# Main attention: both query chunks weighed at once, and the score matmuls placed between the maximum matmuls

**Trace summary.** One profiled execution on the slowest core, in us unless ns is written; L12 is line 12 of the kernel. 1 busy time (PEld: TensorE's weight loads), 2 busy tenths in 40 slices (PEclk: granted clock), 3 DMA queues, 4 the chain that ended last, 5 costly groups with the idle time before them and its releaser, 6 DMA issues. The chain is left out here.

```text
span 3739.7 us, 45951 instructions
## 1 busy us (share of the span) xinstructions
PE 3065.9 (82%) x15226; PEld 1873.4 (50%) x15227; DVE 2505.6 (67%) x3858; ACT 1527.6 (41%) x1799; POOL 986.3 (26%) x564
## 2 busy tenths in 40 slices
PE   7804888755999995898799899895999999989887
PEld 4503777655989994123222232222556556555554
DVE  5567666555666663876676667762787877777775
ACT  2100111122444442155455455563555556555453
POOL 1200566512544543010011011001232323223230
PEclk9955899857999997699999899997999999999999
DMA  3100333351222224302321430301000001101001
GB/s 117 68 30 6 92 81 81 50 183 61 48 68 65 57 33 80 64 25 35 66 45 19 71 56 5 59 9 45 15 32 32 32 31 43 41 21 54 31 18 54
DMA packets 117578, 189.14 MB, mean 51 GB/s; under 512 B 31261, under 2 KB 81458, under 8 KB 110992
## 3 DMA queue, kind: packets, MB, share of 16 engines
q1 hardware_dynamic: 90672, 152.53, 15.9%
q0 software_dynamic: 26752, 34.64, 5.8%
HBM read 124.52 MB, written 60.95 MB: 50 GB/s over the span
## 5 line engine op out<-in xcount | busy, mean ns | idle before, releaser
L2015 DVE TENSOR_REDUCE main_neg_max_half<-main_test 128x1 f32<-128x512 f32 x1024 | 652.4, 686 | 235.8 <-PE main_test L1838 222.4
L1945 ACT ACTIVATE main_probs<-main_score 128x1024 f32<-128x1024 f32 x512 | 501.2, 1023 | 436.3 <-PE main_score L1853 435.7
L1838 PE MATMUL main_test<-main_k_stack,main_q_stack 96*128 96x512 bf16 x1024 | 386.6, 410 | 113.6 <-DVE main_neg_max_half L2015 72.2
L2581 DVE TENSOR_REDUCE packed_neg_max_half<-packed_test 128x1 f32<-128x512 f32 x512 | 331.0, 682 | 156.1 <-PE packed_test L2350 155.7
L2473 ACT ACTIVATE packed_probs<-packed_score 128x1024 f32<-128x1024 f32 x256 | 262.5, 1025 | 422.9 <-PE packed_score L2361 404.6
L2656 DVE TENSOR_TENSOR packed_p_low<-packed_probs,packed_p_high 128x1024 fp32r<-128x1024 f32 x256 | 380.0, 1485 | 15.9 <-ACT packed_p_high L2475 8.4
L1838 PEld LDWEIGHTS main_test<-main_k_stack,main_q_stack 96*128 96x128 bf16 x1024 | 85.9, 98 | 520.8 <-DVE main_neg_max_half L2015 465.5
L1853 PE MATMUL main_score<-main_q_stack,main_k_stack 98*128 98x512 bf16 x1024 | 312.6, 389 | 20.0 <-ACT main_mod L1929 6.0
L1865 PE MATMUL main_acc<-main_probs,main_v 128*32 128x512 f32 x2048 | 279.7, 615 | 5.9 <-DVE main_context L2007 4.3
L2475 ACT ACTIVATE packed_p_high<-packed_score 128x1024 fp32r<-128x1024 f32 x256 | 260.6, 1018 | 0.0
L2350 PE MATMUL packed_test<-packed_k_a,packed_q_a 128*128 128x512 f32 x512 | 204.2, 463 | 54.2 <-POOLq L2521 29.3
(11 more groups left out here) (397 smaller groups left out, 6647.5 us busy)
## 6 DMA issues: line engine op xcount, KB each, us to landing
keep_ffn_w_raw<-in_l_w SPq DMA_DIRECT2D x16, 1024.0 KB, 5.9
keep_ffn_w_raw<-in_l_w SPq DMA_DIRECT2D x24, 512.0 KB, 4.7
main_q_stack<-scratch_q_parts SPq DMA_DIRECT2D x48, 256.0 KB, 9.9
main_k_stack<-scratch_k_parts SPq DMA_DIRECT2D x48, 256.0 KB, 19.3
packed_rden<-scratch_rden SPq DMA_DIRECT2D x32, 256.0 KB, 3.4
scratch_q_parts<-main_parts SPq DMA_DIRECT2D x8, 768.0 KB, 4.0
scratch_k_parts<-main_parts SPq DMA_DIRECT2D x8, 768.0 KB, 6.0
scratch_xn<-linattn_xn SPq DMA_DIRECT2D x4, 1024.0 KB, 6.6
```

Source lines behind the costliest of these rows:

```text
L1838: pe.matmul(take_test()[:, :], q_stack[0:STACK, h, t * P:(t + 1) * P], k_stack[0:STACK, h, chunk_at(chunk)], start=True, stop=True).then_i ...
L1945: act.activation(probs[t % 2][j][:, :], take_unit()[:, :], ACT.Exp).then_inc(unit_used, 1)
L2015: dve.tensor_reduce(neg_max_half[:, x // QC, x % QC:x % QC + 1], take_test()[:, :], AX.X, ALU.max, negate=True).then_inc(test_used, 1)
L2581: dve.tensor_reduce(neg_max_half[:, u // QC, u % QC:u % QC + 1], take_test()[:, :], AX.X, ALU.max, negate=True).then_inc(test_used, 1)
```

**Timings so far.**

| what | us |
|---|---|
| time, median of three runs | 3743.35 |
| span of the profiled execution | 3739.7 |
| TensorE busy with matmuls, whole span | 3065.9 (82%) |
| VectorE busy, whole span | 2505.6 (67%) |
| ScalarE busy, whole span | 1527.6 (41%) |
| main attention: VectorE, 1024 maximum reductions | 652.4, 686 ns each |
| main attention: ScalarE, 512 exponentials | 501.2, 1023 ns each |
| main attention: TensorE, 1024 maximum matmuls | 386.6 |
| main attention: TensorE, 1024 score matmuls | 312.6 |
| main attention: TensorE, 2048 weighing matmuls | 279.7 |

**Task.**

```python
q = (hidden_states @ Wq + bq).reshape(b, s, NH, HD).transpose(0, 2, 1, 3)
...
scores = jnp.einsum('bhqd,bhkd->bhqk', q, k) / jnp.sqrt(jnp.asarray(HD, q.dtype))
mod = jax.nn.sigmoid(hidden_states @ cg_W + cg_b + (cons_vec @ am_W + am_b))
scores = scores * mod.transpose(0, 2, 1)[..., None]
probs = jax.nn.softmax(scores, axis=-1)
ctx = jnp.einsum('bhqk,bhkd->bhqd', probs, v).transpose(0, 2, 1, 3).reshape(b, s, h)
```

**Change tried.**

`HALF_STEP`, run twice per step, is replaced by `WHOLE_STEP`, run once. The four score units of a step come one by one, with two tests after each; both weighing chunks stand together in the middle, after the second pair of tests. Tests that are left over (a transpose, the denominators) come at the end of the step rather than at the end of each half. Only TensorE's order of instructions differs; the instructions, their operands and the other engines' programs are the same.

```diff
-    HALF_STEP = "scores", "test", "scores", "test", "weigh", "test", "test"
+    WHOLE_STEP = "scores", "test", "test", "scores", "test", "test", "weigh", "scores", "test", "test", "scores", "test", "test"
...
-                        heads_done = 0
                         weight = (b, s - 1, last) if s > 0 else None if first else (b - 1, STEPS - 1, False)
-                        for half in range(QC):
-
-                            queue = tests[len(tests) * half // QC:len(tests) * (half + 1) // QC]
-                            for what in plan.HALF_STEP:
-                                if what == "scores":
-                                    scores(g, t, 2 * half + heads_done)
-                                    heads_done = 1 - heads_done
-                                elif what == "test":
-                                    if queue:
-                                        do_test(b, *queue.pop(0))
-                                elif weight:
-                                    weigh(*weight[:2], half, weight[2])
-                            for x in queue:
-                                do_test(b, *x)
+                        heads_done, queue = 0, list(tests)
+                        for what in plan.WHOLE_STEP:
+                            if what == "scores":
+                                scores(g, t, heads_done)
+                                heads_done += 1
+                            elif what == "test":
+                                if queue:
+                                    do_test(b, *queue.pop(0))
+                            elif weight:
+                                for chunk in range(QC):
+                                    weigh(*weight[:2], chunk, weight[2])
+                        for x in queue:
+                            do_test(b, *x)
```

**Forecast.** A loop between TensorE and VectorE through two PSUM buffers sets the pace; 78 us from about 100 steps, plus 5 for the context copy, less some 13 of DMA stalls, gave +70 us: 3813 us, range 3775 to 3845.

**Outcome.** Run time went up by 2.4%.

The changed kernel takes 3836.64 us (median of four runs, 3828.75 to 3851.14) against 3746.85 us for the kernel before in the same comparison: a ratio of 1.0245, 95% interval 1.0227 to 1.0264, some 90 us slower. The span of the profiled execution went from 3739.7 to 3830.7 us. Of these 91 us, 86 lie between the first and the last score matmul of the main attention: 1556.2 to 2547.7 us before, 1557.0 to 2634.2 after.

A forecast was written before the change was run, and what follows sets the result against it.

The forecast's parts named there:

- The direction and the reason: Main attention: the order alone, removing no work, raises VectorE's idle time from 1.26 to about 2.0 us a step; slower by over 0.2%: 0.88.
- a gain possible: Main attention: if TensorE's own streams (5.5 us a step) set the pace, 100 steps save 0.8 us each, 3665 us; chance 0.08.
- The term of one step: Main attention's steady step: the new loop takes some 7.07 us against 6.29, 0.78 us more per step.
- The number of steps: Main attention: of 128 steps 118 have maxima, some at a lower clock lose nothing; about 100 at 0.78 us give 78 us.
- The relief: Main attention: longer steps hide DMA stalls, including VectorE's waits on the denominators' DMA (44.5 us in seven), saving some 13 us.
- the copy: Main attention: the context copy adds about 5 us to the loss.

**Why the prediction was right, and which of its terms were off.**

**The main cause.** Main attention runs at the pace of a loop between TensorE and VectorE: eight maximum matmuls a step, each into one of two PSUM buffers (where TensorE leaves its results) that VectorE frees with a reduction. Whatever TensorE does between two maximum matmuls beyond about 0.4 us leaves VectorE without a full buffer. The change makes that stretch 2.30 us once a step, where it was 1.00 us twice, and VectorE's idle time rises from 1.26 to 1.90 us a step; its waits for the matmuls it reduces and for the transposed maxima rose by 97.5 us in the trace, and the kernel became some 90 us slower. With only the weighings merged the step was 6.48 us and the kernel 1.11% slower; with only the scores moved behind each weighing 7.05 us and 1.55%; with half of each reduction left out and the new order kept the step fell from 6.80 to 5.74 us. So the reductions carry the loop, and both halves of the change starve them.

**The direction and the reason: right.** The prediction said that the order alone, with no work added, would leave VectorE idle longer, about 2.0 us a step; 1.90 was measured. Its 3813 us was 24 below the 3836.64 us measured, within its range of 3775 to 3845. It held a gain possible if TensorE's own work, put at 5.5 us a step, set the pace; the step stayed at 6.80 us, and even with half of each reduction left out it was 5.74.

**The term of one step: too large.** It forecast 0.78 us more per step; an undisturbed step lost 0.51. Its loop began with six reductions at 0.63 us and the release of a buffer, 3.89 us; from the first reduction (2167.38) to the eighth maximum matmul (2171.15) passed 3.77, because eight reductions came in 4.91 us, a single one of them 0.69, which is 0.60 from one to the next. It counted 2.0 us for the two weighings, and standing together they took 1.86. These two make up 0.26 of the 0.27 us.

**The number of steps: near, but the losses lay elsewhere, and the sum came out by luck.** It took some 18 of the 118 steps with maxima as free of loss because they run at a low clock after a stall. Ten steps ran at least in part at the lower clock before; together they became 4.0 us shorter, so for these it held. It put 100 steps at 0.78 us each, 78 us, and the 118 steps did grow by 76.5 us in sum. But at 0.51 us all 118 would have lost only 60; steps 2 and 6 of the groups with maxima lost 25 us more than that, which the prediction did not have, and a term too large for the undisturbed step stood in for it.

In the steps with a key projection the clock itself got worse. In one of them the clock was granted in full throughout before; after the change TensorE had stood still for 1.25 us, waiting for a reduction that came behind the gate multiplication, and then ran the weighings at a granted clock of 0.57 for 3.4 us, close to the lower of its two levels (1.2 of 2.4 GHz). The changed kernel's timeline and windows there:

```profile
2215.63 1.22 DVE L1996 TENSOR_TENSOR main_proj<-main_proj,main_mod 128x1024 f32<-128x1024 f32 x1 [3.87 <-ACT main_proj L1930]
...
2217.51 0.39 PE L1838 MATMUL main_test<-main_k_stack,main_q_stack 96*128 96x512 bf16 x1 [1.25 <-DVE main_neg_max_half L2013]
...
2218.65 3.33 PE L1865 MATMUL main_acc<-main_probs,main_v 128*32 128x512 f32 x16
...
2222.77 2.48 DVE L2013 TENSOR_REDUCE main_neg_max_half<-main_test 128x1 f32<-128x512 f32 x4 [3.32 <-PE main_test L1838]
```

```profile
core 0: us, PE busy (x) PEld busy (x) DVE busy (x) ACT busy (x) POOL busy (x), PEclk, DMA share, GB/s
...
2217.50:2218.60 1.10, 0.88 (x2) 0.20 (x2) 1.10 (x2) 0.00 (x0) 0.96 (x2) 0.78 0.00 0
2218.60:2222.00 3.40, 3.40 (x18) 0.70 (x18) 0.74 (x2) 0.00 (x0) 3.12 (x3) 0.57 0.00 0
```

The weighings took 3.33 us in place of 1.92, VectorE waited 3.32 us, and that step grew from 10.3 to 13.5 us. The other five of its kind, after (the same columns; before, all six show 1.00 and 10.3 to 10.4 us):

```profile
1635.40:1648.90 13.50, 11.27 (x40) 3.43 (x40) 6.92 (x11) 4.91 (x7) 7.36 (x5) 0.87 0.02 4
1775.60:1789.00 13.40, 11.22 (x40) 3.43 (x40) 7.00 (x11) 4.94 (x7) 7.36 (x5) 0.87 0.01 3
1925.70:1939.00 13.30, 11.19 (x40) 3.46 (x40) 6.81 (x11) 4.84 (x6) 7.37 (x5) 0.87 0.01 2
2065.90:2079.10 13.20, 11.24 (x40) 3.47 (x40) 6.80 (x11) 4.90 (x6) 7.36 (x5) 0.87 0.01 2
...
2356.40:2368.30 11.90, 9.72 (x40) 3.27 (x40) 6.70 (x11) 4.91 (x6) 7.37 (x5) 1.00 0.01 3
```

The clock fell in five of the six, which lost about 3.0 us each; the sixth kept it and lost 1.5. Together they hold 16.6 of the 84.7 us by which the steps grew. If the sixth shows what such a step loses without the fall, the clock's part is an estimated 1.5 us in each of the five, 7 to 8 us in all; it is no rival to the main cause, as the mean granted clock of the whole execution is 0.897 in both kernels. The Trainium skill, in "TensorE: Matmul & The Clock Gate" under "What's actually happening", says that the throttled clock is the default and that activity releases it; the trace agrees as far as the fall came within about a microsecond of the end of a standstill.

**Terms that the prediction did not have.** First, the step in which the maxima are joined lost 1.4 to 1.5 us, not 0.5: 19.2 us in 13 groups. VectorE's extra work there now delays four maximum matmuls ahead of the weighings, where before two stood ahead and a weighing ran meanwhile, and the transposed maxima are the first thing VectorE gets after its idle time. The traces support this reading: summed over all 16 groups, the two orders with four maximum matmuls ahead of the merged block (the change, and the one with maximum matmuls straight behind the block) lost 22.9 and 23.4 us in that step and 21.0 and 24.5 us in step 2 of the groups. The two with two ahead (the merging alone, and the scores moved alone) lost 1.6 and 6.9 us there, and 5.3 and 6.2. No run changed that place alone, so the reading is argued and not shown. Second, ten steps at the end have no maxima. There ScalarE set the pace at 4.2 us, one exponential after the other; two weighings in a row keep TensorE from the next scores long enough that ScalarE runs dry, and those steps take 5.0 us, with an idle time of ScalarE of 1.25 us in each, 8.2 us in all. With the weighings merged alone they take 5.0 us too, with the scores moved alone 4.7. Some 4.5 of the 91 us fall behind the last score matmul; no run tells them from the scatter of the runs (3743.1 to 3750.82 us before).

**The relief and the copy: smaller.** It forecast that longer steps would hide some 13 us of DMA waits. The wait for the denominators fell by 6.6 us, from 44.5 to 37.9. The steps 0, 1 and 3 of the groups with maxima, in which the DMA waits and nearly all of the low clock fall, lost 13.5 us less than 0.51 us each; for the two together the prediction had set down some 27 (18 steps at 0.78 us and 13). It also had 5 us for the copy of the finished context on VectorE. Where such a copy falls into a step 1 without a DMA wait or a lower clock, in four groups, the step lost 0.77 us, 0.26 more than an undisturbed one; in the other groups the trace does not separate it.

The Trainium skill says in "Perfetto Trace Analysis" under "Matmul Optimizations" that matmuls should run back to back in batches, because the engine scales its power with its use. That is about the clock, and the mean granted clock did not rise here (0.897 in both). The batch of weighings did gain, 1.86 us against 2 x 1.00 us, and the kernel still lost, because the engine that this batch keeps waiting was the one in the loop. The same page says under "Optimizing Tensor Performance" that matmul groups should rotate through PSUM banks so that evacuation overlaps the next group. The trace agrees: while VectorE reduces eight times in 4.91 us, TensorE goes on with scores and further maximum matmuls. It also shows that two buffers cover only about 0.4 us of other work here.

**What to carry to other kernels.**

Where one engine feeds another through two buffers, look at the longest stretch in which the feeder does something else, and price it as that stretch less what the buffers hold; here the reductions (4.91 to 5.04 us) and those differences add up to the step in four orders. Work that must interrupt the feeding is best cut up, with the feeding resumed straight after each piece: here a step took 6.29 us with the weighings apart and 6.48 with them in one piece. A wait that grows by just the kernel's loss, as ScalarE's did here, need not be its cause: it has to fall when the suspected engine alone is relieved.

**What the runs showed of the hardware.**

A maximum reduction of 512 columns shows 0.69 us alone and 0.60 us from one to the next in a row of eight; 256 columns took 0.75 us for two. Sixteen weighing matmuls in one block took 1.86 us to the next matmul, eight took 1.00.

A standstill of TensorE does not always cost the clock. In the step above 1.25 us of waiting went ahead of weighings of 3.33 us; in another step 1.18 us of waiting went ahead of weighings at full pace. What tells the two apart these runs don't show. The changed kernel's timeline of the second:

```profile
2180.90 0.39 PE L1838 MATMUL main_test<-main_k_stack,main_q_stack 96*128 96x512 bf16 x1 [1.18 <-DVE main_neg_max_half L2013]
...
2181.81 1.92 PE L1865 MATMUL main_acc<-main_probs,main_v 128*32 128x512 f32 x16
```
